# Attention scores of a transformer block: fp32 matmuls from 32-row groups in place of stacked bf16 parts, with the maxima of two heads beside the exponentials of two others

## What was changed

Keys and queries are rotated and stay in fp32 in SBUF. ScalarE copies them twice (copy_rows): one copy holds the even key heads and zeros in place of the odd ones, the other the reverse, so that a head is a group of 32 partitions, 16 rows of it and 16 that are zero in the keys but for one row of ones. The queries of that row get the negated maximum by a small DMA (neg_rows). No parts are made and nothing is stored to DRAM. Scores are fp32 matmuls that contract over the 32 partitions of a head. Heads go in pairs ("lanes"): both lanes of a pair lie in different groups of 32 partitions, and the pair after them in the two others. A pair takes 11 units of maxima and 11 of exponentials. At each step TensorE is given one unit of exponentials of pair p and one unit of maxima of a pair ahead, and ScalarE takes the exponential of both lanes in one instruction. The causal mask is now added by TensorE in both forms, and VectorE's reduction is a plain maximum of at most 512 columns. Splitting of the weights is shared out anew between GpSimd and ScalarE.

```diff
 WB = len(W_BLOCKS)
-PARTS = 3
-TERMS = [PARTS, PARTS, 1]
-STACK = sum(TERMS) * HD
-STACKM = STACK + PARTS
-SLOTS = 4
+LANES = 2
+PAIRS = [(0, 2), (4, 6), (1, 3), (5, 7)]
+HEADS = [pair[lane] for pair in PAIRS for lane in range(LANES)]
...
 NU, NS = len(UNITS), len(STEPS)
-TURN_AFTER = 6
+LEAD = 4
+SPLIT_AT = ST // 2
+MAX_UNITS = [[(1, 0, 2 * P)]] + [[(g, CHUNK, P * (g + 1))] for g in (4, 5, 6)]
+MAX_UNITS += [[(2, 0, 3 * P), (0, 0, P)], [(3, 0, CHUNK)], [(7, CHUNK, 2 * CHUNK)]]
+MAX_UNITS += [[(g, 0, CHUNK)] for g in (4, 5, 6, 7)]
+NM = len(MAX_UNITS)
...
+        def rows_of(n):
+
+            return slice(n // 2 * GROUP, (n // 2 + 1) * GROUP)
+
...
-            def load_q(c):
-                sp.wait_ge(q_stored[c], 16 * PARTS)
-                if c >= 2:
-                    sp.wait_ge(stack_done, 2 * (c - 1) - 1)
-                row, cols = 0, slice(c * 2 * COLS, (c + 1) * 2 * COLS)
-                for m, terms in enumerate(TERMS):
-                    sp.dma_start(q_rows[c % 2][row:row + terms * HD, :, :, :].rearrange("p n h t -> p (n h t)"),
-                                 q_dram[m, :, :, cols].to_broadcast([HD, terms, 2 * COLS])).then_inc(q_in[c % 2], 16)
-                    row += terms * HD
...
+            def same_row():
+
+                pool.memset(own_rows[:, :], 0.0).then_inc(rows_set, 1)
+                pool.wait_ge(rows_set, 1)
                 for h in range(GH):
+                    pool.affine_select(out=own_rows[:, :], in_=own_rows[:, :], compare_op=ALU.not_equal, fill=1.0, base=-h * GR,
+                                       pattern=[[0, GH], [-1, GR]], channel_multiplier=1).then_inc(rows_set, 1)
+                    pool.wait_ge(rows_set, h + 2)
...
+            def copy_rows(r, odd):
+
                 kind, c = ROPES[r]
+                act.wait_ge(roped, r + 1)
+                if r == 0:
+                    act.wait_ge(masks_in, 32)
+                mine = half_rows[:, odd:odd + 1]
+                if kind == "k":
+                    act.activation(k_rows[:, odd, c * CHUNK:(c + 1) * CHUNK], by_cos[r], ACT.Identity,
+                                   bias=half_rows[:, 2 + odd:3 + odd], scale=mine).then_inc(rows_done[odd], 1)
+                else:
+                    to = q_rows[:, odd, :].rearrange("p (g h r) -> p h g r", h=GH, r=GR)[:, 2 * c:2 * c + 2, :, :]
+                    act.activation(to, by_cos[r].rearrange("p (h g r) -> p h g r", h=2, r=GR), ACT.Copy, scale=mine
+                                   ).then_inc(rows_done[odd], 1)
...
+            def neg_rows(p):
+
+                act.wait_ge(neg_turned, p + 1)
+                if p:
+                    act.wait_ge(neg_in[p - 1], 16 * LANES)
+                act.activation(neg_max[:, :], max_bank[neg_entry(p) % MRING][0:LANES * ST, 0:P], ACT.Copy, scale=-1.0
+                               ).then_inc(neg_copied, 1)
+                act.wait_ge(neg_copied, p + 1)
+                for lane, n in enumerate(PAIRS[p]):
+                    odd = n % 2
+                    row = rows_of(n).start + (1 - odd) * HD
+                    act.dma_start(q_rows[row:row + 1, odd, :].rearrange("m (g c) -> m g c", c=GCOLS),
+                                  neg_max[lane * ST:(lane + 1) * ST, :]).then_inc(neg_in[p], 16)
...
+            def exp_unit(p, e):
                 j, tiles = UNITS[e]
+                i = NU * p + e
                 if j != UNITS[e - 1][0] or e == 0:
+                    step = NS * p + j
                     if step >= PRING:
                         act.wait_ge(pv_done, step - PRING + 1)
+                act.wait_ge(ring_filled, LANES * (i + 1))
                 t, q0, _ = tiles[0]
                 cols = sum(c[2] for c in tiles)
                 at = q0 - GCOLS * t
+                act.activation(probs[:, (NS * p + j) % PRING, :, at:at + cols], exp_banks[i % ERING][:, :, 0:cols], ACT.Exp,
                                scale=SCALE).then_inc(ring_read, 1)
...
+            def max_unit(m):
+                p, u = divmod(m, NM)
+                if u == 0 and p >= 2:
+                    dve.wait_ge(neg_turned, p - 1)
+                for lane in range(LANES):
+                    dve.wait_ge(scores_max, LANES * m + lane + 1)
+                    bank, at = max_bank[max_entry(m, lane) % MRING], 0
+                    for g, k0, k1 in MAX_UNITS[u]:
+                        col = LANES * ST + lane * SPLIT_AT + g - SPLIT_AT if k0 else lane * ST + g
+                        done = dve.tensor_reduce(maxima[:, p % 2, col:col + 1], bank[:, at:at + k1 - k0], X, ALU.max)
+                        at += k1 - k0
+                    done.then_inc(max_read, 1)
+
+            def join_max(p):
+
+                dve.wait_ge(max_read, LANES * NM * (p + 1))
+                both = maxima[:, p % 2, 0:LANES * ST].rearrange("p (l g) -> p l g", g=ST)[:, :, SPLIT_AT:]
+                rest = maxima[:, p % 2, LANES * ST:].rearrange("p (l g) -> p l g", g=SPLIT_AT)
+                dve.tensor_tensor(both, both, rest, ALU.max).then_inc(max_joined, 1)
...
+            def room(entry):
+
+                if entry >= MRING:
+                    before = entry - MRING
+                    if before in NEG_ENTRY:
+                        pe.wait_ge(neg_copied, NEG_ENTRY[before] + 1)
                     else:
+                        m, lane = MAX_ENTRY[before]
+                        pe.wait_ge(max_read, LANES * m + lane + 1)
+
+            def max_scores(m):
+                p, u = divmod(m, NM)
+                if m == 0:
+                    pe.wait_ge(rows_done[0], len(ROPES))
+                    pe.wait_ge(rows_set, GH + 1)
+                    pe.wait_ge(mask_set, 1)
+                if p == 2 and u == 0:
+                    pe.wait_ge(rows_done[1], len(ROPES))
+                for lane, n in enumerate(PAIRS[p]):
+                    room(max_entry(m, lane))
+                    rows, odd = rows_of(n), n % 2
+                    bank, at = max_bank[max_entry(m, lane) % MRING], 0
+                    for g, k0, k1 in MAX_UNITS[u]:
+                        to = bank[:, at:at + k1 - k0]
+                        diagonal = k1 == P * (g + 1)
+                        mm = pe.matmul(to, q_rows[rows, odd, g * GCOLS:(g + 1) * GCOLS], k_rows[rows, odd, k0:k1],
+                                       start=True, stop=not diagonal)
+                        if diagonal:
+                            mm = pe.matmul(to[:, k1 - k0 - P:], own_rows[rows, :], later[rows, :], start=False, stop=True)
+                        at += k1 - k0
+                    mm.then_inc(scores_max, 1)
+
+            def turn_max(p):
+
+                room(neg_entry(p))
+                pe.wait_ge(max_joined, p + 1)
+                pe.transpose(max_bank[neg_entry(p) % MRING][0:LANES * ST, 0:P], maxima[:, p % 2, 0:LANES * ST], ident[:, :]
+                             ).then_inc(neg_turned, 1)
+
+            def exp_scores(p, e):
+                i = NU * p + e
                 if i >= ERING:
                     pe.wait_ge(ring_read, i - ERING + 1)
+                if i == 0:
+                    pe.wait_ge(v_copied, 2 * HALVES)
+                if e == 0:
+                    pe.wait_ge(neg_in[p], 16 * LANES)
+                for lane, n in enumerate(PAIRS[p]):
+                    rows, odd, at = rows_of(n), n % 2, 0
+                    for t, q0, cols in UNITS[e][1]:
+                        to = exp_banks[i % ERING][:, lane, at:at + cols]
+                        diagonal = q0 == GCOLS * t
+                        mm = pe.matmul(to, k_rows[rows, odd, t * P:(t + 1) * P], q_rows[rows, odd, q0:q0 + cols],
+                                       start=True, stop=not diagonal)
+                        if diagonal:
+                            mm = pe.matmul(to[:, 0:GCOLS], later[rows, :], own_rows[rows, :], start=False, stop=True)
+                        at += cols
+                    mm.then_inc(ring_filled, 1)
+
+            def times_values(p, j):
...
+                    for lane in range(LANES):
+                        v = v_all[:, t, p, 2 * lane:2 * lane + 2, :].rearrange("p b d -> p (b d)")
+                        for h in range(GH):
+                            head = probs_of(p, j, t, lane).rearrange("p (g h r) -> p g h r", h=GH, r=GR)[:, :, h, :]
+                            rows = slice(h * GROUP, (h + 1) * GROUP)
+                            if p < LAST_PAIR:
+                                mm = pe.matmul(o_ps[lane][rows, GR * t:].rearrange("p (g r) -> p g r", r=GR), v, head,
+                                               start=(t == 0 and lane == 0), stop=(t == ST - 1), skip_group_check=True)
+                                continue
...
+            for c in range(QC):
+                queries(c)
             for k in range(KT):
                 values_by_rows(0, k)
+            for k in range(NP * NM + NM + LEAD):
+                p, e = divmod(k - NM - LEAD, NU)
+                if p >= 0:
+                    exp_scores(p, e)
```

(170 more changed lines are left out.)

592 lines of the change are left out of this document (111 added, 481 removed).

## The computation

```python
x = x + attn(layernorm(x))        # x: 2 x 1024 x 512, fp32
x = x + ffn(layernorm(x))         # silu(x Wg) * (x Wu), then Wd; inner width 1376
# attn: 32 query heads and 8 key heads of width 16; four query heads share a key head
q, k = rope(x @ Wq.T), rope(x @ Wk.T)
v = x @ Wv.T
logits = where(causal, (q @ k.T) / sqrt(16), -big)
out = softmax(logits) @ v
return out @ Wo.T
```

## Where the time went without the edit

| | |
|---|---|
| time, median of 3 runs | 198.85 us (197.29 to 202.18) |
| the profiled execution's own time | 200.68 us |
| its span on the slowest core | 198.7 us |
| TensorE busy | 166.4 us (84%) |
| VectorE busy | 122.5 us (62%) |
| ScalarE busy | 104.1 us (52%) |
| GpSimd busy | 85.5 us (43%) |
| moved by DMA | 20.71 MB |

### One profiled run, no edit

How to read it: one execution, slowest core, us unless ns; L and a number is a source line. 1 busy time by engine, 2 the same in 40 slices (tenths; PEclk the granted TensorE clock), 3 DMA queues, 4 the chain that set the end, 5 groups by cost and what they waited for, 6 DMA issues and landing times.

```text
span 198.7 us, 3847 instructions; the slowest of 8 cores (191.0 to 198.7 us)
## 1 busy us (share of the span) xinstructions
PE 166.4 (84%) x1388; PEld 112.0 (56%) x1388; DVE 122.5 (62%) x279; ACT 104.1 (52%) x219; POOL 85.5 (43%) x130
## 2 busy tenths in 40 slices
PE   5389987898405999788999996989679999999993
PEld 4278764676102243333344442545379999999992
DVE  2589597796703565696869956933853555664222
ACT  3399446716401487755596776665474344343121
POOL 8991679102050035346044727545000555666300
PEclk9999999999955699997999999999979999999998
DMA  6997000673890004167272930553200351000002
GB/s 150 273 293 261 5 2 0 198 153 100 157 134 9 1 16 113 47 174 256 96 209 84 336 114 7 165 210 131 82 3 0 106 132 43 0 0 2 3 0 106
DMA packets 11616, 20.71 MB, mean 104 GB/s; under 512 B 2461, under 2 KB 5021, under 8 KB 11597
## 3 DMA queue, kind: packets, MB, share of 16 engines
q1 hardware_dynamic: 11408, 20.42, 35.5%
q10 hardware_dynamic: 189, 0.04, 0.1%
HBM read 18.32 MB, written 2.10 MB: 103 GB/s over the span
## 4 chain that ended last, share of the span: by engine, by line
PE 51%; DMA 17%; DVE 8%; POOL 6%; SPq 6%; issue 6%; ACT 3%; POOLq 0%; ACTq 0%; DVEq 0%
PE banks L1400 16%; PE banks L1412 8%; PE banks L1270 7%; DMA k_stack<-k_rows_dram 6%; PE banks L1293 6%; PE banks L1243 5%; DMA q_rows_dram<-q_parts 4%; DMA x_in<-in_x_keys 3%; PE banks L1311 2%; SPq L409 2%; SPq L400 2%; DMA q_stack<-neg_max_t 2%; DMA q_rows<-q_rows_dram 2%; DVE stats L871 2%; PE banks L1273 1%
## 5 line engine op out<-in xcount | busy, mean ns | idle before, releaser
L970 DVE CUSTOM_DVE_ANT_0 masked<-banks,mask 128x1024 bf16<-128x1024 f32 (+3 forms) x64 | 46.3, 752 | 22.6 <-PE banks L1243 22.1
L730 ACT ACTIVATE probs<-banks 128x512 f32<-128x512 f32 (+3 forms) x88 | 43.0, 523 | 32.3 <-PE banks L1273 27.6
L1243 PE MATMUL banks<-k_stack,q_stack 112*128 112x512 bf16 (+1 forms) x96 | 27.0, 351 | 12.9 <-DMA k_stack<-k_rows_dram 9.5
L1270 PE MATMUL banks<-q_stack,k_stack 115*128 115x512 bf16 (+1 forms) x96 | 31.8, 347 | 3.0 <-ACT probs L730 1.5
L1400 PE MATMUL banks<-xn_hi,up_hi 128*128 128x256 f32 (+1 forms) x88 | 25.5, 290 | 0.0
L1400 PE MATMUL banks<-xn_lo,up_hi 128*128 128x256 f32 (+1 forms) x88 | 25.3, 288 | 0.0
L1400 PE MATMUL banks<-xn_hi,up_lo 128*128 128x256 f32 (+1 forms) x88 | 25.3, 287 | 0.0
L1293 PE MATMUL banks<-probs,v_all 128*32 128x256 f32 (+7 forms) x448 | 24.9, 307 | 0.0
L590 POOL CAST wd_hi<-wd_raw 128x512 fp32r<-128x512 f32 (+1 forms) x8 | 9.7, 1211 | 29.5 <-PE banks L1412 29.5
L1270 PEld LDWEIGHTS banks<-q_stack,k_stack 115*128 115x128 bf16 x96 | 9.5, 99 | 20.9 <-ACT probs L730 8.8
L1243 PEld LDWEIGHTS banks<-k_stack,q_stack 112*128 112x128 bf16 x96 | 8.6, 103 | 22.0 <-DMA k_stack<-k_rows_dram 9.8
(11 more groups left out here) (158 smaller groups left out, 342.2 us busy)
## 6 DMA issues: line engine op xcount, KB each, us to landing
up_raw<-in_wgu_t SPq DMA_DIRECT2D x10, 512.0 KB, 4.9
wd_raw<-in_wd_t SPq DMA_DIRECT2D x10, 256.0 KB, 3.0
x_in<-in_x_keys SPq DMA_DIRECT2D x8, 256.0 KB, 6.6
q_rows<-q_rows_dram SPq DMA_DIRECT2D x8, 192.0 KB, 3.8
k_stack<-k_rows_dram SPq DMA_DIRECT2D x2, 576.0 KB, 10.2
wo_raw<-in_wo_t SPq DMA_DIRECT2D x4, 256.0 KB, 3.2
w_raw<-in_wqkv_t SPq DMA_DIRECT2D x1, 768.0 KB, 10.7
k_rows_dram<-k_parts SPq DMA_DIRECT2D x2, 384.0 KB, 3.3
```

Source lines behind the costliest of these rows:

```text
L730: act.activation(probs[:, (NS * n + j) % PRING, at:at + cols], ring_ps[i % ERING][:, 0:cols], ACT.Exp, scale=SCALE).then_inc(ring_read, 1)
L970: dve.tensor_tensor_reduce(masked[:, i % MRING, 0:w], max_ps[:, b0:b0 + w], mask[:, SEQ - w:], 1.0, NEG, ALU.add, ALU.max, maxima[:, n % 2 ...
L1243: mm = pe.matmul(max_ps[:, b0 + k0:b0 + k1], q_stack[s][0:STACK, g * GCOLS:(g + 1) * GCOLS], k_stack[0:STACK, n, k0:k1], start=True, stop= ...
L1270: mm = pe.matmul(ring_ps[i % ERING][:, at:at + cols], k_stack[0:STACKM, n, t * P:(t + 1) * P], q_stack[s][0:STACKM, q0:q0 + cols], start=T ...
```

## Measured

The edit cost 11.7% of the run time.

The changed kernel took 222.49 us (median, 221.63 to 224.0) where the kernel before took 199.43 us in the same series: a ratio of 1.117 (95% interval 1.104 to 1.130). It is slower by 23 us; the forecast was 181 us. In some executions the cores of one die have a lower clock and take longer, so where a run has a ratio, it and the profiled execution are what I go by.

A forecast was written before the change was run, and what follows sets the result against it. Attention was taken as held first by the parts' way through DRAM, then by TensorE: 36 us plus 84 (18 + 42 + 20 and four 1 us joins) is 120 for 137.2, so 198.85 less 17 gives 181 us, range 170 to 201.

The forecast's parts named there:

- the double step: Attention stage: a step of exponentials beside a later pair's maxima, put at 1.45 us; 29 of them make 42 us.
- the stretch of maxima ahead of it: Attention stage before the first exponential: 15 steps of maxima alone at 1.2 us, 18 us.
- The DRAM round trip goes, and the last sums come at 120 in place of 137 us: Attention stage: without storing and loading parts through DRAM, the last head's sums are joined at 120 us, not 137.2.
- The join that I took for the end at 137.2 us: End of attention before the change: the last head's sums joined at 137.2 us, with some 61.5 us following that stays.
- The first maximum at 36 us: Start of attention: all four rotations now come before the first maximum, which was put at 36 us.
- 15 steps of maxima alone take 18 us, by VectorE's rate: Before the exponentials: VectorE's reductions, about 1.1 us a step, 1.2 with more instructions, make 15 steps 18 us.
- scores at 0.7 us a step: Double step on TensorE: 419 score columns per head on average, 0.7 us if row groups of both lanes and pairs overlap.
- The values: Double step on TensorE: the value matmuls, put at 0.6 us per step.
- the gaps between shapes: Double step on TensorE: changes between array shapes, put at 0.1 us per step.
- 15 last steps in 20 us: End of attention: the 15 last steps at 1.35 us each, 20 us.
- The way to the other side: Rival: row groups do not overlap across instructions; with turns, 29 steps cost 0.7 us more, 202 us; slower had 0.14.

## Looking back

### Why the prediction was wrong

**The main cause.** The changed kernel is 23 us slower (222.5 against 199.4 us) because fp32 score matmuls over 32 rows hold TensorE longer than the bf16 matmuls over stacks did: 15.3 us for each pair (two key heads) in place of 9.4. With only the operands of the score matmuls read as bf16, and everything else as changed, the kernel took 199.5 us, and the whole slowdown was gone, at a lower clock (a mean of 0.79 to 0.86 on the eight cores, for 0.89 to 0.94). In the sum of the forecast this is the double step, put at 1.45 us and measured at 2.03, and the stretch of maxima ahead of it, put at 18 us and measured at 27.7. The granted clock is a smaller part of the loss: with transposes that kept it up before the first exponential, six of eight cores were some 5 us faster.

**"The DRAM round trip goes, and the last sums come at 120 in place of 137 us": wrong.** The chain before did wait until 61.8 us for the stacks, but head 0 went another way and had its exponentials from 49.9 us; the second head began at 70.5. In the changed kernel nothing is exponentiated before 70.2 us. The join that I took for the end at 137.2 us is that of the first half of the last head's sums; the same join came at 157.3. The round trip's time was not won; it was filled with maxima. Even in bf16 the first exponential came at 61.4 us, and the kernel was level with the one before.

**"The first maximum at 36 us": 42.5.** On the slowest core TensorE sat idle for 4.3 us until GpSimd had split the last weight block, behind the rotations in its program, and then ran twelve value matmuls (5.1 us, at a mean clock of 0.55) that stand ahead of the first maximum in TensorE's order. I had counted the rotations and not these.

**"15 steps of maxima alone take 18 us, by VectorE's rate": 27.7.** VectorE's rate was priced about right: with the scores in bf16 the stretch took 18.4 us, VectorE busy for 14.4 of it. The price of the fp32 matmuls was left out of it. With VectorE reading only 32 columns a slice, and the scores in fp32, it still took 21.1 us. TensorE set most of it: only two of four row groups stream, at 0.96 us for 512 columns at the full clock, and from 55 to 75 us the granted clock was 0.50, which is 1.2 of 2.4 GHz, although TensorE's records fill the stretch. Full-array transposes in between kept it at 1.00 and the stretch then took 24.8 us with them in it. The wait for VectorE to free a bank has a share in it, too, which no run separates from the clock's. The value matmuls of the second half and their transposes, which I had left out, lie in it too.

**"1.45 us a double step (one unit of exponentials beside one of maxima of a later pair), because the row groups run together as column groups do": 2.03 (22.3 us for 11 steps).** The mechanism is right. The trace has matmuls of four row groups starting within 30 ns of each other. With the pairs rearranged so that neighbours share their row groups, the third pair took 23.4 us in place of 19.5, at a clock of 1.00 in both, as 1.3 us of its maxima ran beside exponentials in place of 5.9. (The whole kernel took 248 us then, most of it by a clock of 0.50 in the first pair.) The Trainium skill, in "TensorEngine Tiling (Array Packing)", section "Key Properties", says that tiles operate independently and can execute in parallel; the trace agrees, by these starts. What failed is the size of the term: I put scores at 0.7 us a step, and they are 1.39. First, 512 columns take 0.96 us and not 0.82, as 0.53 us pass between the first and the second pass: 9.3 us of exponentials a pair for 7.7. Second, 6.0 of 12.2 us of a pair's maxima ran with no exponentials beside them. In four of eleven steps the maxima belong to the next pair but one, which has the same row groups. In the others a unit of 512 columns may stand beside one of 256, and the two lanes' maxima start apart, which makes them last longer. With VectorE reading only 32 columns, which leaves hardly a wait for banks, a pair took 21.3 us, so these waits are 1.0 us of it. How the other 5 us divide was not tried. Even with full overlap the scores of a pair would have taken 9.3 us, where the kernel before took 9.4, at a mean clock of 0.90: by the measured price this term had nothing to win.

The values were overrated in turn, 4.2 us a pair for 6.6, and the gaps between shapes underrated, 2.1 us for 1.1.

**"15 last steps in 20 us": 31.6** (127.3 to 158.9). I had left out the output projections of three pairs, which fall between these steps (5.5 us of the chain that ended last), and ScalarE's copies of the sums, which stand in that chain with 1.5 us; the clock of the last pair is 0.86.

**The way to the other side** was named: exponentials and maxima in turns, 202 us. What came is a pair between full overlap and none (6.2 of 12.2 us of its maxima beside exponentials), with the longer stretch ahead and the half clock on top. I gave 0.14 to slower. The value matmuls of the trace before showed groups of array columns run together at equal widths (0.57 us for 256 columns), and I took that for overlap of row groups across units of unequal width.

### What to carry to other kernels

An fp32 matmul of 32 rows and 512 columns held its row group for 0.96 us here, in two passes, where a bf16 one over 112 rows took 0.23. With all four row groups streaming that is an even price, and with fewer it is a loss, so count, step by step, the widths that stand side by side and whether their groups differ, and price a step by the longer one. A wait in the chain is won only if the work that was done during it, and the short way that something took around it, are counted as well: ask when the first piece of the next stage starts, before and after. When work leaves TensorE, look at the granted clock of the same stretch before counting the gain.

### What the hardware showed that I had not expected

- The clock was low while TensorE's records left no gap. It fell to 0.50 at 55 us and stayed there to 75 us, mostly with two of four row groups streaming and TensorE busy for 5.00 of each 5 us. With the maxima in bf16 beside fp32 exponentials it was 0.50 from 55 to 165 us, 10.00 of 10 us busy from 80 to 100, and the one execution of that kernel, with less to do, took 240.9 us in place of 222.5. The Trainium skill, in "TensorE: Matmul & The Clock Gate", part 1, says that activity releases the throttle; from 55 to 75 us in the one kernel and from 80 to 100 in the other the clock stayed at its lower level with TensorE busy throughout.
- Nine times three 128x128 transposes held the clock at 1.00 from 41 to 108.6 us (core 2) and made six of eight cores about 5 us faster, their own cost included.
- The two passes of an fp32 matmul do not start next to each other: the first passes of four row groups started at 82.09 to 82.12 us, and the second ones at 82.62 to 82.65.
